# A root moved from POOL to ACT, in-place scans with two of their products on POOL, and a new merge of two streams of batches

### What does this kernel compute?

```python
xa = _ln(x, ln1_w, ln1_b)
sx = jnp.concatenate([state[:, 1:2] - xa[:, :1], xa[:, :-1] - xa[:, 1:]], axis=1)
xxx = jnp.tanh((xa + sx * maa_x) @ maa_w1).reshape(b, l, 5, DM)
xxx = jnp.einsum('blfd,fde->blfe', xxx, maa_w2)
xk, xw, xv, xr, xg = ...          # xa + sx * (maa_stack + xxx)
w = jnp.exp(-jnp.exp(time_decay + jnp.tanh(xw @ td_w1) @ td_w2))
r, k, v = xr @ Wr.T, xk @ Wk.T, xv @ Wv.T
g = jax.nn.silu(xg @ Wg.T)

def step(s, rkvw):                # s: (b, 32, 8, 8)
    a = k_t[..., :, None] * v_t[..., None, :]
    out = jnp.einsum('bhi,bhij->bhj', r_t, u * a + s)
    return a + w_t[..., :, None] * s, out

_, out = jax.lax.scan(step, s0, rkvw)
m = og.mean(-1, keepdims=True)                      # og: out by heads of 8
va = ((og - m) ** 2).mean(-1, keepdims=True)
og = ((og - m) / jnp.sqrt(va + 1e-05)).reshape(b, l, e) * gn_w + gn_b
x1 = x + og * g @ Wo.T
xc = _ln(x1, ln2_w, ln2_b)                          # then the channel mix of xc
return x1 + rr * (kk @ Wfv.T)
```

### What does the change do?

The power -0.5 of the group norm (POOL) becomes a Sqrt on ACT and a reciprocal on DVE. The scan buffers have rows of 257 columns: k·v stands in columns 1 to 256 and the initial state in column 0, the scans write in place, and the product with r takes columns 0 to 255; the third buffer `s_pre` is gone. The rows in memory have 257 columns too, filled once at the start. POOL takes the k product of half 1 and the r product of half 0; DVE keeps the k product of half 0, all scans, and the r product of half 1. The order of the middle steps (mixes, decay, r, k, v, g) is new. `lk` becomes a kept weight, and two weight places are loaded earlier. The scale and shift by gamma and beta are fused with the normalisation. `TURNS` is new as a whole.

```diff
-SHIFT = ["n4", "N4", "n5", "N5"] \
-    + ["r0", "r1", "f2", "r4.v", "f1", "r3", "r4", "f3", "r4.r", "f0", "r4.k", "f4", "r4.g", "r5"] + ["r6", "R6", "r7", "R7", "r8", "r9", "R9", "r10", "r11", "n6", "N6"] \
-    + ["r12", "r13", "r14", "r15"]
+MIDDLE = ("f2", "f1", "r4.v", "r3", "f3", "f0", "r4", "r4.r", "f4", "r4.k", "r4.g")
+SHIFT = ["n4", "N4", "n5", "N5", "r0", "r1", *MIDDLE, "r5", "r6", "R6", "r7", "R7", "r8", "r9", "R9", "r10", "r11",
+         "n6", "N6", "r12", "r13", "r14", "r15"]
...
-    4, 1, 1, 1, 2, 1, 2, 1, 29, 1, 6, 1, 9, 1, 4, 1, 2, 1, 4, 1, 4, 3, 2, 5, 2, 8, 1, 14, 1, 7, 2, 1, 1, 7, 1, 1, 1,
...
+    2, 1, 1, 1, 5, 1, 4, 1, 5, 1, 37, 2, 11, 2, 1, 1, 1, 14, 1, 2, 1, 5, 1, 8, 2, 9, 1, 8, 2, 2, 4, 3, 1, 2, 1, 2, 5,
...
-        for name in ("n1", "n2", "x2", "n3", "x3", "r15"):
+        for name in ("n2", "x2", "n3", "x3", "r5", "r15"):
...
-          (("lq", "lk", "lv", "lo"), ("r", "k", "v", "g")))
+          (("lq", "lv", "lo"), ("r", "k", "v", "g")))
...
-            self.kv_a = [stf[:, 2048 * i:2048 * i + 2048].rearrange("p (j t) -> p j t", j=8) for i in range(2)]
-            self.s_pre = stf[:, 4096:4096 + 8 * 257].rearrange("p (j t) -> p j t", j=8)
+            self.kv = [stf[:, 2056 * i:2056 * i + 2056].rearrange("p (j t) -> p j t", j=8) for i in range(2)]
...
-                sp.dma_start(z.scr_v.rearrange("(c p) t -> p c t", p=P), z.vT).then_inc(z.v_out.sem, 16)
...
+                sp.dma_start(z.scr_v.rearrange("(c p) t -> p c t", p=P)[:, :, 1:S + 1], z.vT).then_inc(z.v_out.sem, 16)
...
-                    sp.dma_start(z.kv_a[i].rearrange("p j t -> p (j t)"),
+                    sp.dma_start(z.kv[i].rearrange("p j t -> p (j t)"),
                                  z.scr_v.rearrange("(h o j) t -> h o (j t)", o=1, j=8)[16 * i:16 * i + 16]
-                                 .broadcast_to([16, 8, 8 * S])).then_inc(z.va_in.sem, 16)
+                                 .broadcast_to([16, 8, 8 * (S + 1)])).then_inc(z.va_in.sem, 16)
...
-                if it == 0 and last("n1"):
+                if it == 0 and z.s == 0:
...
-                yield "R9"
-                pool.wait_ge(z.gv_ok.sem, z.gv_ok.at(it, 1))
-                pool.tensor_tensor(z.gr[:, :], z.gs[:, :], mhalf[:, :], ALU.pow).then_inc(z.gr_ok.sem, 1)
+                yield "r5"
+                if last("r5") and it + 1 < B // STREAMS:
+                    load(2, 0, (it, "g"))
+                yield "r6"
+                pool.wait_ge(z.va_in.sem, z.va_in.at(it, 2))
+                pool.wait_ge(lin_act.sem, LIN_OUT[z.b(it), "k"])
+                pool.tensor_tensor(z.kv[1][:, :, 1:S + 1], z.kv[1][:, :, 1:S + 1],
+                                   z.kT[:, 1:2, :].broadcast_to([P, 8, S]), ALU.mult).then_inc(z.kv1_ok.sem, 1)
+                yield "R6"
+                pool.wait_ge(z.sc0_ok.sem, z.sc0_ok.at(it, 1))
+                pool.wait_ge(lin_act.sem, LIN_OUT[z.b(it), "r"])
+                pool.tensor_tensor(z.kv[0][:, :, 0:S], z.kv[0][:, :, 0:S],
+                                   z.rT[:, 0:1, :].broadcast_to([P, 8, S]), ALU.mult).then_inc(z.rs0_ok.sem, 1)
                 yield "n6"
                 added(it, z, "wo")
                 power(it, z, 6)
...
-                    load(2, 0, (it, "g"))
...
-                for k, (f, n) in enumerate(((2, "v"), (1, None), (3, "r"), (0, "k"), (4, "g"))):
...
+                for step in MIDDLE:
+                    yield step
+                    if step in MIX_OF:
+                        pe.wait_ge(z.xm_ok.sem, z.xm_ok.at(it, MIXED.index(MIX_OF[step]) + 1))
+                    if step[0] == "f":
+                        mixed(int(step[1]))
+                    elif step == "r3":
+                        decay_in()
+                    elif step == "r4":
+                        decay_out()
+                    else:
+                        if step == "r4.v":
+                            weights(it, 2, 1)
+                        feats(it, z, step[3], W[step[3]], 0, z.xm[:, MIX_OF[step]])
 
...
-                pe.wait_ge(z.rs_ok.sem, z.rs_ok.at(it, 2))
+                pe.wait_ge(z.rs0_ok.sem, z.rs0_ok.at(it, 1))
+                pe.wait_ge(z.rs1_ok.sem, z.rs1_ok.at(it, 1))
...
+            for z in batches:
+                act.dma_start(z.scr_v.rearrange("(c p) t -> p c t", p=P),
+                              s_mul[:, 0:S + 1].rearrange("p (o t) -> p o t", o=1).broadcast_to([P, C, S + 1])
+                              ).then_inc(v_set.sem, 16)
...
+                yield "R9"
+                act.wait_ge(z.gv_ok.sem, z.gv_ok.at(it, 1))
+                act.activation(z.gr[:, :], z.gs[:, :], ACT.Sqrt).then_inc(z.gr_ok.sem, 1)
...
-                lk(normalise(it, z, 4, z.res[1]))
-                for n, op in (("gamma", ALU.mult), ("beta", ALU.add)):
-                    dst = z.res[0] if n == "beta" else z.tok
-                    lk(dve.tensor_tensor(c2(dst[:, :]), c2(z.tok[:, :]),
-                                         row(n).rearrange("p (o f) -> p o f", o=1).broadcast_to([P, C, H]), op))
+                for c in range(C):
+                    at = slice(c * H, c * H + H)
+                    ins = dve.scalar_tensor_tensor(out=z.tok[:, at], in0=z.res[1][:, at], scalar=z.mv[:, 2 * c:2 * c + 1],
+                                                   in1=row("gamma"), op0=ALU.subtract, op1=ALU.mult)
+                lk(ins)
+                dve.wait_ge(z.ln_rstd.sem, z.ln_rstd.at(it, 5))
+                for c in range(C):
+                    at = slice(c * H, c * H + H)
+                    ins = dve.scalar_tensor_tensor(out=z.res[0][:, at], in0=z.tok[:, at], scalar=z.rstd[:, c:c + 1],
+                                                   in1=row("beta"), op0=ALU.mult, op1=ALU.add)
...
+
+                def scans(i):
+                    for j in range(8):
+                        ins = dve.tensor_tensor_scan(z.kv[i][:, j, 1:S + 1], z.wT[:, i, :], z.kv[i][:, j, 1:S + 1],
+                                                     s0[:, i, j:j + 1], ALU.mult, ALU.add)
+                    return ins
+
+                yield "r6"
+                dve.wait_ge(z.va_in.sem, z.va_in.at(it, 2))
                 for i in range(2):
-                    yield f"r{6 + i}"
-                    dve.wait_ge(z.va_in.sem, z.va_in.at(it, i + 1))
-                    lk(dve.tensor_tensor(z.kv_a[i], z.kv_a[i], z.kT[:, i:i + 1, :].broadcast_to([P, 8, S]), ALU.mult))
-                    yield f"R{6 + i}"
-                    lk(dve.tensor_copy(z.s_pre[:, :, 0:1], s0[:, i, :].rearrange("p (j o) -> p j o", o=1)))
-                    for j in range(8):
-                        ins = dve.tensor_tensor_scan(z.s_pre[:, j, 1:S + 1], z.wT[:, i, :], z.kv_a[i][:, j, :],
-                                                     s0[:, i, j:j + 1], ALU.mult, ALU.add)
-                    lk(ins)
-                    ins = dve.tensor_tensor(z.kv_a[i], z.s_pre[:, :, 0:S], z.rT[:, i:i + 1, :].broadcast_to([P, 8, S]),
-                                            ALU.mult)
-                    ins.then_inc(z.rs_ok.sem, 1)
-                    if i == 0:
-                        dve.wait_ge(z.rs_ok.sem, z.rs_ok.at(it, 1))
+                    dve.tensor_copy(z.kv[i][:, :, 0:1], s0[:, i, :].rearrange("p (j o) -> p j o", o=1))
+                lk(dve.tensor_tensor(z.kv[0][:, :, 1:S + 1], z.kv[0][:, :, 1:S + 1],
+                                     z.kT[:, 0:1, :].broadcast_to([P, 8, S]), ALU.mult))
+                yield "R6"
+                scans(0).then_inc(z.sc0_ok.sem, 1)
+                yield "R7"
+                dve.wait_ge(z.kv1_ok.sem, z.kv1_ok.at(it, 1))
+                lk(scans(1))
+                dve.tensor_tensor(z.kv[1][:, :, 0:S], z.kv[1][:, :, 0:S], z.rT[:, 1:2, :].broadcast_to([P, 8, S]),
+                                  ALU.mult).then_inc(z.rs1_ok.sem, 1)
                 yield "r8"
                 t = full(it, z, "so")
                 dve.tensor_tensor(z.t0, t[:, :], z.t2, ALU.add).then_inc(lin_dve.sem, 1)
@@ -1438,8 +1477,9 @@
...
+                lk(dve.reciprocal(z.gs[:, :], z.gr[:, :]))
                 for c in range(C):
-                    ins = dve.tensor_tensor(rows(z.t1, c), rows(z.t1, c), spread(z.gr[:, :], c), ALU.mult)
+                    ins = dve.tensor_tensor(rows(z.t1, c), rows(z.t1, c), spread(z.gs[:, :], c), ALU.mult)
                 ins.then_inc(z.og_ok.sem, 1)
...
```

More of the change, by code:

```diff
@@ L200 @@
 LNS = 7
-MIXED = (2, 1, 3, 0, 4)
+MIXED = [int(n[1]) for n in MIDDLE if n[0] == "f"]
+MIX_OF = {"r4.v": 2, "r3": 1, "r4.r": 3, "r4.k": 0, "r4.g": 4}
 RES = ("ao", "co", "mo", "lo", "no", "go")
@@ L282, in __init__ @@
             self.scr_kt = nc.dram_tensor(f"scr_kt{s}", (3, H, S), BF, kind="Internal").ap()
-            self.scr_v = nc.dram_tensor(f"scr_v{s}", (H, S), F32, kind="Internal").ap()
+            self.scr_v = nc.dram_tensor(f"scr_v{s}", (H, S + 1), F32, kind="Internal").ap()
             self.scr_gk = nc.dram_tensor(f"scr_gk{s}", (3, 64, S), BF, kind="Internal").ap()
@@ L306, in __init__ @@
```

(52 more changed lines are left out.)

### Where does the old version spend its time?

The page is one execution under the profiler, slowest core; times in us unless marked ns, Lnnn a source line. Parts: engine busy times, 40 slices in busy tenths (PEclk is TensorE's granted clock), DMA queues, the critical chain, the costliest instruction groups (busy, mean ns, idle before and its releaser), DMA issues.

```text
span 1164.3 us, 18366 instructions
## 1 busy us (share of the span) xinstructions
PE 914.1 (79%) x6608; PEld 660.2 (57%) x6608; DVE 684.2 (59%) x2145; ACT 663.0 (57%) x1409; POOL 132.5 (11%) x114
## 2 busy tenths in 40 slices
PE   3989989899999997465388997979998988934525
PEld 2656666677766564243155665758786755623413
DVE  2678747365545667638465795654635356683653
ACT  1668746578878874021055784666978796711201
POOL 4000110120011000131320000012010100003021
PEclk9799989999999998677578898999999998967856
DMA  8001404250113030031040012232302110304000
GB/s 263 1 1 45 122 1 87 73 150 17 42 53 114 1 92 1 0 91 37 0 145 1 1 46 49 66 93 96 71 7 54 45 33 1 91 0 91 0 1 18
DMA packets 33256, 61.16 MB, mean 53 GB/s; under 512 B 4272, under 2 KB 25264, under 8 KB 30672
## 3 DMA queue, kind: packets, MB, share of 16 engines
q1 hardware_dynamic: 26800, 36.73, 13.3%
q0 software_dynamic: 5936, 21.63, 5.5%
q10 hardware_dynamic: 432, 1.64, 0.4%
HBM read 51.20 MB, written 8.78 MB: 52 GB/s over the span
## 4 chain that ended last, share of the span: by engine, by line
PE 53%; DVE 22%; ACT 11%; issue 5%; POOL 5%; DMA 3%; SPq 0%; POOLq 0%; DVEq 0%
PE psL L643 14%; PE psB L732 9%; PE psL L650 7%; ACT pq L997 5%; PE psL L788 5%; PE psA L719 5%; PE psO L750 5%; ACT pt L1007 4%; POOL gr L603 4%; DVE stk L1404 4%; DVE pq L1253 3%; PE psA L704 3%; PE psL L671 3%; DVE psA L1244 2%; DVE stk L1407 2%
## 5 line engine op out<-in xcount | busy, mean ns | idle before, releaser
L997 ACT ACTIVATE pq<-pq,rmax 128x256 f32<-128x256 f32 (+1 forms) x640 | 326.2, 554 | 50.3 <-DVE rmax L1253 48.3
L1253 DVE CUSTOM_DVE_ANT_0 pq<-psA,pm 128x256 f32<-128x256 f32 (+1 forms) x512 | 230.9, 488 | 157.7 <-PE psA L704 145.7
L732 PE MATMUL psB<-ident,pq 128*128 128x128 f32 x1536 | 249.4, 289 | 19.0 <-ACT pt L1007 18.0
L1007 ACT ACTIVATE pt<-psB 128x512 f32<-128x512 f32 x384 | 229.1, 600 | 56.1 <-PE psB L732 55.0
L732 PEld LDWEIGHTS psB<-ident,pq 128*128 128x128 f32 x1536 | 178.9, 146 | 87.6 <-ACT pt L1007 43.1
L643 PE MATMUL psL<-actT,place 128*128 128x256 f32 x448 | 116.8, 416 | 11.1 <-DMA place<-in_W_w_co 5.5
L750 PE MATMUL psO<-pt,pm 128*32 128x128 f32 (+1 forms) x2048 | 109.0, 344 | 7.0 <-ACT pt L1007 6.9
L643 PEld LDWEIGHTS psL<-actT,place 128*128 128x128 f32 x448 | 90.8, 210 | 31.9 <-issue 10.9
L551 POOL TENSOR_TENSOR rstd<-veps,mhalf 128x2 f32<-128x2 f32 x28 | 21.6, 773 | 738.2 <-DVE veps L1193 590.3
L704 PE MATMUL psA<-stk 96*128 96x256 bf16 (+1 forms) x512 | 98.5, 275 | 2.6 <-DMA stk<-scr_q 2.6
L671 PE MATMUL psL<-ident,tok 128*128 128x128 f32 x160 | 31.0, 325 | 81.3 <-DVE tok L1199 71.7
(11 more groups left out here) (142 smaller groups left out, 1164.7 us busy)
## 6 DMA issues: line engine op xcount, KB each, us to landing
stk<-scr_v SPq DMA_DIRECT2D x8, 1024.0 KB, 9.4
place<-in_W_w POOLq DMA_DIRECT2D x4, 1024.0 KB, 6.5
place<-in_W_m POOLq DMA_DIRECT2D x4, 1024.0 KB, 6.6
scr_q<-stk SPq DMA_DIRECT2D x8, 384.0 KB, 2.8
stk<-scr_q SPq DMA_DIRECT2D x8, 384.0 KB
stk<-scr_q SPq DMA_DIRECT2D x8, 256.0 KB
place<-in_W_w_qkv POOLq DMA_DIRECT2D x2, 768.0 KB, 6.4
scr_kc<-stk SPq DMA_DIRECT2D x4, 384.0 KB, 2.7
```

The costliest lines, as they stand in the source:

```text
L732: mm = pe.matmul(t[:, j * P:j * P + P], p[:, j * P:j * P + P], ident[:, :], is_transpose=True, start=(j == 0), stop=True, skip_group_check ...
L997: ins = act.activation(p[:, j * keys:j * keys + keys], p[:, j * keys:j * keys + keys], ACT.Exp, bias=z.rmax[:, col:col + 1], scale=-1.0)
L1007: act.activation(pt_tile(r, i % 4), psB[n % T_RING][:, :], ACT.Copy).then_inc(p_full.sem, 1)
L1253: ins = dve.tensor_tensor_reduce(pq_tile(q)[:, j * keys:j * keys + keys], s[:, j * keys:j * keys + keys], low, 1.0, -NEG, ALU.add, ALU.min ...
```

### How long did it take before?

| | |
|---|---|
| median of 3 runs | 1166.03 us (1162.93 to 1169.74) |
| the profiled execution | 1166.13 us, span 1164.3 us, mean granted TensorE clock 0.886 |
| busy, share of the span | PE 79%, PEld 57%, DVE 59%, ACT 57%, POOL 11% |
| the chain that ended last | PE 53%, DVE 22%, ACT 11%, issue 5%, POOL 5%, DMA 3% |
| of it by line | POOL `gr` L603 4%, DVE `stk` L1404 4%, DVE `stk` L1407 2% |
| stretch 1062.30 to 1072.90 us | POOL busy 10.54 us, DVE 0.03, PE and ACT 0.00 |
| stretch 1098.97 to 1119.30 us | DVE busy 20.00 us, PE, ACT and POOL 0.00, granted clock 0.53 |
| small operations | ACT L1044 128x2 0.20 us, DVE L1439 128x64 0.20 us; DVE L1346 (gamma, beta) 128x512 0.69 us each |

### Faster or slower?

Change in run time: -7.0%.

| | before | after |
|---|---|---|
| median | 1167.88 us (4 runs, 1162.93 to 1169.98) | 1085.37 us (4 runs, 1080.86 to 1089.97) |
| busy, profiled execution | DVE 684.2 us, ACT 663.0, POOL 132.5 | DVE 679.6 us, ACT 676.8, POOL 122.3 |
| mean granted TensorE clock | 0.886 | 0.922 |

The ratio is 0.9299, 95% interval 0.9248 to 0.935: 82.5 us less, where 45 us less had been forecast and the range ended at 1100 us.

The account below looks back on a forecast made before the run. The prediction took the chain of the RWKV block closing each of four batches as the bound, one engine working while others wait. Root 30, state stage 12, gamma and beta 3: 45 us off, 1121 us, range 1100 to 1145.

Parts of the forecast that it names:

- this order: New merge of the two streams: may move the time either way, counted as nothing; the middle steps' order was not priced.
- the root: Closing RWKV block: four POOL powers of 10.55 us become about 1.9 us each, 34 us off, 30 after loads back.
- the state stage: RWKV block: one product of each half goes to POOL, hidden behind DVE's scans; 18 us, counted as 12.
- The direction: Whole kernel: faster by over 0.5% at chance 0.93, within 0.5% at 0.03, slower at 0.04.
- the table loaded back: ACT after each Sqrt: up to 1.3 us each where ACT has the next work, leaving 30 of 34 us.
- the strongest way to the other side: POOL's large products slowed by DVE's scans, attention tiles placed worse: all 45 us lost and more, about 1175 us; slower 0.04.
- Gamma and beta: Group norm's scale and shift: two 0.69 us operations fewer a batch, small ones grow; 0.8 us a batch, 3 us.

### Why the prediction missed the size

The main cause of the 82.5 us is twofold, and each half was shown by a run. The root's move from POOL to ACT: made alone on the kernel before it took 44.5 us off (1165.8 to 1121.3), and undone alone in the kernel after it put 37 us on (1085.4 to 1122.4). The new order of steps, that is the merge of the two streams and the order of the middle steps of the RWKV block: undone together in the kernel after they put 43 us on (1128.7 us). The steps of the forecast that failed are that it counted nothing for this order, and that it had the root too small and the state stage too large.

The in-place scans, the two products on POOL, the earlier weight loads and the fused gamma and beta together won nothing in the old order: the kernel with all of them took 1128.7 us, with the root alone 1121.3. Nor did they with the new merge and the old middle order: 1120.2 us with them, 1112.0 without. In the new order only the products on POOL were taken back, for 5.7 us; whether the new order is worth its 43 us on a kernel without these parts was not measured.

**The direction, and that the root leads.** The direction was right. The root is the larger half when made alone on the kernel before; in the kernel after it and the order weigh about the same. All four powers of 10.5 us were on the chain, with nothing beside the last two.

**The size of the root: 30 us forecast, 44.5 measured.** The forecast put 1.9 us in place of 10.55 and took off another 4 us in all for the table loaded back. In the kernel after, in the last batch, 1.11 us stand where 10.85 stood, since the table load of 1.28 us runs while DVE still sums. Over four batches DVE's wait and the reciprocals together fell from 42.6 us to 5.1 with the root alone and to 5.5 in the kernel after, that is by 37.5 and 37.1 us; the second is what undoing the root cost. So the first term that was too small is the root's own, 34 us for 37, and the second is the 4 us for loading back: the two stretches that hold two roots each became 36 us shorter in all with the root alone, which leaves some 1.5 us of the 37.5 for the loads back. The Trainium skill's page ScalarE: Activation LUTs (What ACT_TABLE_LOAD costs) puts a switch of tables at 1283 ns and a drain of 1380 ns more. The load's 1.28 us agrees. The drain does not, and the measurement decides: in the last batch with the root alone the load starts 0.01 us after the operation before it (1091.36 + 0.60 to 1091.97), and the Sqrt 0.02 us after the load (1091.97 + 1.28 to 1093.27).

The third term was not in the sum at all. Between the roots, the 459.5 us from the end of batch 1 to the root of batch 2 became 450.5 with the same instructions in the same order, at a granted clock of 0.97 for 0.94 in a stretch of 397.2 us. Less time at 1.2 GHz is a gain that a sum of durations doesn't hold. It is not tied to the root, though: with the root on ACT and all else of the change, but the old order of steps, the attentions after batch 1 took 371.1 us at 0.94, where with the root alone they took 362.2 at 0.98. What set the clock there is open, and so is the cause of some 9 of the 44.5 us.

**The state stage: 12 us forecast, about 6 measured.** The step that failed is that POOL's product would be hidden behind DVE's scans. POOL's products lasted 4.15 to 4.51 us, below the 5.1 estimated, and DVE did have scans to do meanwhile; but it stood still. In the last batch two operations on two SBUF inputs took 4.29 us in place of 0.88, and sixteen scans 14.24 in place of 10.5. With both products back on DVE the kernel took 1091.1 us, 5.7 more, with intervals that just overlap, and DVE's busy time was 684.8 us for 679.6, where eight products of 2.29 us make 18.3. Of what the products save DVE, 13 of 18 us came back as stretched operations beside them. The forecast had named this, DVE and POOL on the same memory, as the strongest way to the other side; it came, but the other way round (DVE was the one stretched, POOL's products took 4.15 to 4.51 us), and it took back some 12 of the 18 us that the forecast started from, not 45.

The Trainium skill's page SBUF — State Buffer (Who interferes with whom) says that a DVE instruction with two SBUF inputs and a GpSimd instruction that reads SBUF can't run together: one holds the shared port for its whole length and the other waits, while a DVE instruction with at most one SBUF input, outside DVE's two-port modes, passes. The trace agrees on both. During batch 0's product on POOL, in the kernel after (timeline, POOL and then DVE):

```profile
443.87 4.17 POOL L615 TENSOR_TENSOR stk<-stk,oh 128x2048 f32<-128x2048 f32 x1 [13.86 <-DVE stk L1434]
```

```profile
446.10 0.42 DVE L1281 CUSTOM_DVE_ANT_0 pq<-psA,pm 128x256 f32<-128x256 f32 x1
446.44 0.09 DVE L1281 DVE_READ_ACCUMULATOR2_ANT rmax<- 128x1 f32 x1
446.44 2.15 DVE L1434 TENSOR_TENSOR_SCAN stk<-oh,s0b,stk 128x256 f32<-128x256 f32 x1
```

The softmax operation, with one input in PSUM, takes its usual 0.42 us; the scan, with both in SBUF, takes 2.15 instead of 0.73 us and ends 0.55 us after POOL's product does. So a product beside softmax tiles is cheap, and one beside scans and mixes is not: this one cost a scan 1.4 us, the two of the last batch cost DVE 7.1. Which of them it falls beside follows from the order of steps.

**The order: nothing counted, 43 us measured.** This is the largest miss. The forecast said that the new merge may move the time either way and counted nothing, and it didn't price the new order of the middle steps. But the order fixes what every engine does next, and so how long TensorE waits for the other engines in the closing blocks, where the steps are short and depend on one another. The two parts of the order must be taken together. With the old merge the new middle order took 1124.7 us, with the new merge the old middle order 1120.2, with both old 1128.7, with both new 1085.4: alone they are worth 4 and 8 us, with intervals that overlap that of both old, together 43. (With the root alone on the kernel before, the new merge was worth 9 us, 1121.3 to 1112.0.)

Two waits show why. In the profiled executions, TensorE's matmuls waited and worked (us):

| order of steps | for a layer norm | for a mix | idle in all | busy, for the same 6608 matmuls |
|---|---|---|---|---|
| both old | 74.2 | 17.1 | 218.3 | 911.6 |
| new middle order, old merge | 75.8 | 2.3 | 215.0 | 909.5 |
| old middle order, new merge | 53.0 | 34.3 | 217.2 | 896.6 |
| both new | 52.4 | 1.3 | 191.3 | 887.7 |

With the new merge TensorE waits 21 to 23 us less for layer norms. But with the old middle order, where the product that reads a mix follows the mix at once, the same merge adds 17 us of waiting for mixes, and the idle time in all is back where it was. The new middle order takes that wait away. Under the old merge it takes away 15 us too, yet TensorE's idle time in all falls by only 3; where the rest went was not followed. The place is shown by runs: the new merge confined to the closing blocks of batches 0 and 1 gave 19 us, confined to those of batches 2 and 3 17 us, of 39.

**Gamma and beta: 3 us forecast.** No run has it by itself. By the rows DVE's three operations of 0.73, 0.69 and 0.69 us a batch became two of 0.88, some 0.35 us less, an estimate of 1.4 us in all where the forecast had 0.8 us a batch. The operations were saved, but the fused ones are longer.

What stays open: what sets the granted clock in the attentions, and how much of the 43 us of order comes through the clock (0.903 with the whole old order, 0.922 after). Between these two profiled executions, 50.9 us apart in span, TensorE's idle time fell by 27.0 us and its busy time by 23.9 for the same matmuls, so the share may be large.

### What carries over to other kernels?

Where a kernel follows one fixed order of steps, a new order is a change of its own: count the short waits between two engines in the stages of dependent steps (here 1.70 us for a product that directly followed its mix) and price their removal, and don't judge a new merge with an old step order or the reverse: here they were worth 8 and 4 us alone and 43 together. A small operation on a slow path that all engines wait for is worth its full length less what replaces it, times its count (here 37 of 42.6 us). When the granted clock differs between two executions of the same work, compare the stretches one by one before a gain is put down to the edit. Before work goes from DVE to POOL, look at what DVE does in that time: if its operations have two inputs in SBUF, they stand for the rest of POOL's operation (here 13 us came back of 18 moved).

### What did the runs show of the hardware?

- The power of 128x64 on POOL takes 10.5 us, the same operation on 128x2 0.71 us; a Sqrt of 128x64 on ACT takes 0.26 us and the reciprocal on DVE 0.55 us.
- POOL's product of 128x2048 takes 4.15 to 4.18 us in seven of eight cases and 4.51 us where it began during a scan (at 1032.85 us); DVE's takes 2.29 us.
- A table load of ACT takes 1.28 us, with 0.02 us or less between it and the operations on either side in the last batch with the root alone, and it can run before the input of the operation behind it is ready (at 1052.05 us in the kernel after, where that input was ready at 1053.44).
- The same stretch of attentions, some 2666 matmuls, took 371.1 us at a granted clock of 0.94 and 362.2 us at 0.98.
